# Moving part of the fourth attention's value projections into earlier stages of an eight-core decoder kernel

## What was changed

The values of blocks 0 to 7 are projected earlier: blocks 0 to 4 in the second feed-forward, between the transposes of the third attention's values and the transpose of the expert weights, block 5 ahead of the third attention's layer norm, and 6 and 7 behind its query projection. All key and value projections are plain fp32, and the rounding and the rests are gone. VectorE subtracts the second largest logit. The loads follow: keys' and values' weights come one stage earlier, the query weights one later and to another place, and the last feed-forward's second load also waits for the first four products of the fourth attention.

```diff
+                def less_second(t):
+                    for half in range(2):
+                        l = lg[:, t, half * HALF:(half + 1) * HALF, :]
+                        nc.vector.tensor_tensor(l, l, m2[:, t, :].unsqueeze(1).broadcast_to([P, HALF, O]), ALU.subtract).then_inc(dm, 1)
...
                 two_largest(0)
                 two_largest(1)
+                less_second(0)
                 mix(0)
+                less_second(1)
                 mix(1)
...
-                eng.wait_ge(*b_in)
-                for t in range(T):
-                    eng.wait_ge(tm, 2 * t + 1)
-                    for half in range(2):
-                        l = lg[:, t, half * HALF:(half + 1) * HALF, :]
-                        nc.gpsimd.tensor_tensor(l, l, m2[:, t, :].unsqueeze(1).broadcast_to([P, HALF, O]), ALU.subtract).then_inc(dm, 1)
...
+                for b in range(EARLY3_IN_L1):
+                    values3_early_scalar(ss, b)
...
                     values_turn(n)
+                for b in range(EARLY3_IN_L1):
+                    values3_early_tensor(b)
...
+                for b in range(EARLY3_IN_L1, EARLY3 - 2):
+                    values3_early_scalar(ss, b)
                 ln_scalar(eng, 4)
+                values3_early_scalar(ss, EARLY3 - 2)
...
+                for b in range(EARLY3_IN_L1, EARLY3 - 2):
+                    values3_early_tensor(b)
                 ln_tensor(eng, 4)
                 xnT_ready(eng, 4)
-                eng.wait_ge(vt_cp, CTILES // VFILL)
                 project(QU, xnT, a2_wq)
+                for b in range(EARLY3 - 2, EARLY3):
+                    values3_early_tensor(b)
...
-                weights3_rest(gs.eng)
-                context3_rest(gs.eng, FIRST3)
                 for b in range(KEYS3_BETWEEN):
                     keys3_gpsimd(gs, b)
-                    context3_rest(gs.eng, b + SLOTS3)
...
-                weights3_round(eng)
-                context3_round(eng, FIRST3)
                 at = {2: [(turned, 0)], 3: [(silu, 0)], 6: [(hidden_turned, 0), (silu, 1)], 8: [(hidden_turned, 1)]}
                 for b in range(KEYS3_BETWEEN):
                     keys3_scalar(ss, b)
-                    context3_round(eng, b + SLOTS3)
...
+        EARLY3 = 8
+        a3_wk, a3_wv, early_val, a3_wo = W3([KB, G3 * P]), W3([KB, G3 * P]), W3([EARLY3, G3 * P]), W3([H3, D])
...
-        a3_in = load(4, sem("a3_weights"), (a3_wk, d["a3_wk"]), (a3_wv, d["a3_wv"]), (a3_wq, d["a3_wq"]))
-        a3_out_in = load(5, sem("a3_out_weights"), (a3_wo, d["a3_wo"]), order=0)
+        a3_in = load(3, sem("a3_weights"), (a3_wk, d["a3_wk"]), (a3_wv, d["a3_wv"]))
...
+        a3_kT, a3_wq, late_val = K3([G3, CT]), K3([KB, H3 * P]), K3([CTILES - EARLY3, G3 * P])
+        a3_out_in = load(5, sem("a3_out_weights"), (a3_wo, d["a3_wo"]), (a3_wq, d["a3_wq"]), order=0)
...
-        def project3(to, b, w, w_high, w_low):
-
-            if FIRST3 <= b <= LAST3:
-                nc.tensor.wait_ge(rests3, RESTS3 + parts3_step(b))
-            for kb in range(KB):
-                if FIRST3 <= b <= LAST3:
-                    m = three(to, (x3_h[b % SLOTS3][:, kb, :], ctxT_r[:, kb, columns3(b)]), (w_high[:, kb, :], w_low[kb]), kb == 0, kb == KB - 1)
-                else:
-                    m = nc.tensor.matmul(to, ctxT[:, kb, columns3(b)], w[:, kb, :], start=kb == 0, stop=kb == KB - 1)
+                m = nc.tensor.matmul(to, ctxT[:, kb, columns3(b)], w[:, kb, :], start=kb == 0, stop=kb == KB - 1)
             return m
...
-            if b < CTILES - LATE:
+            if EARLY3 <= b < CTILES - LATE:
                 values3_tensor(b, V3B)
...
+        EARLY3_BANKS = (5, 6, 5, 6, 5, 6, 0, 1)
+
+        def values3_early_tensor(b):
+
+            if b == 0:
+                nc.tensor.wait_ge(*a3_in)
+                nc.tensor.wait_ge(vt_cp, CTILES // VFILL)
+            after(nc.tensor, v3_cp, b - 1)
+            project3(ps[:, EARLY3_BANKS[b], :], b, a3_wv).then_inc(v3m, 1)
+
+        def values3_early_scalar(ss, b):
+            values3_scalar(ss, b, EARLY3_BANKS[b])
...
                     sp.wait_ge(v3_cp, CTILES)
+                    sp.wait_ge(A3_PRODUCTS, EARLY3 // 2)
```

More of the change, by code:

```diff
@@ L88, in build @@
         xnT = sb("xnT", [P, KB, TOK])
-        with nc.sbuf_tensor("ctxT", [P, KB, CT], F32) as ctxT:
-            pass
-        ctxT_r = sb("ctxT_r", [P, KB, CT], F32R)
+        ctxT = sb("ctxT", [P, KB, CT])
         ident = sb("ident", [P, P])
@@ L385, in build @@
         EXPERT_ROUNDED, EXPERT_PARTS, VECTOR_PARTS = sem("experts_rounded"), sem("experts_rests"), sem("vector_parts")
-        SPLIT3_PARTS = 11
         def experts(name, k, weights, down, take_in, take, small_after, NB, E, act_scale, biased, done, blocks_done, between,
@@ L725, in l3_ffn @@
             return experts("m3", 7, (wab, first), (w2, second), take, carve(C, SPLIT_WORDS, C_WORDS), 6.5, NB, 9, 1.0, False, 1, 16, None,
-                           carve(C_r, 0, SPLIT_WORDS), (17 + SPLIT3_PARTS, 16 + SPLIT3_PARTS, 3), True)
+                           carve(C_r, 0, SPLIT_WORDS), (17, 16, 3), True)
         def l1_attention():
@@ L949, in l1_attention @@
             return tensor, scalar, vector, gpsimd
+        EARLY3_IN_L1 = 5
         def l1_ffn():
@@ L1515, in scalar @@
                 last.then_inc(qp, 1)
+                values3_early_scalar(ss, EARLY3 - 1)
                 eng.wait_ge(zeroed, 3)
@@ L1833, in l2_ffn @@
             return tensor, scalar, vector, gpsimd
-        A3_QUERIES = sem("a3_queries")
+        A3_QUERIES, A3_PRODUCTS = sem("a3_queries"), sem("a3_products")
         H3, G3 = 16, 4
@@ L1840, in build, with a3_val @@
         W3 = carve(B, 0, B_WORDS)
-        a3_wk, a3_wv, a3_wq, a3_wo = W3([KB, G3 * P]), W3([KB, G3 * P]), W3([KB, H3 * P]), W3([H3, D])
-        a3_in = load(4, sem("a3_weights"), (a3_wk, d["a3_wk"]), (a3_wv, d["a3_wv"]), (a3_wq, d["a3_wq"]))
-        a3_out_in = load(5, sem("a3_out_weights"), (a3_wo, d["a3_wo"]), order=0)
+        EARLY3 = 8
+        a3_wk, a3_wv, early_val, a3_wo = W3([KB, G3 * P]), W3([KB, G3 * P]), W3([EARLY3, G3 * P]), W3([H3, D])
+        a3_in = load(3, sem("a3_weights"), (a3_wk, d["a3_wk"]), (a3_wv, d["a3_wv"]))
         assert W3.at[0] - H3 * D == A3_LATE_AT
         K3 = carve(C, 0, C_WORDS)
-        a3_kT, a3_val = K3([G3, CT]), K3([CTILES, G3 * P])
+        a3_kT, a3_wq, late_val = K3([G3, CT]), K3([KB, H3 * P]), K3([CTILES - EARLY3, G3 * P])
+        a3_out_in = load(5, sem("a3_out_weights"), (a3_wo, d["a3_wo"]), (a3_wq, d["a3_wq"]), order=0)
+        def a3_val(b):
+            return early_val[:, b, :] if b < EARLY3 else late_val[:, b - EARLY3, :]
         a3_qT = K3([BATCH, H3, ROWS])
@@ L1854, in build @@
         w3_ok = VECTOR_PARTS
[L1857 to L1873, removed]
         def columns3(b):
             return slice(b * P, (b + 1) * P)
[L1878 to L1889, removed]
-            for kb in range(KB):
-                last = nc.gpsimd.tensor_tensor(wv_l[kb], a3_wv[:, kb, :], wv_h[:, kb, :], ALU.subtract)
-            last.then_inc(rests3, 1)
-        def context3_round(eng, b):
-            if FIRST3 <= b <= LAST3:
-                after(eng, v3m, b - SLOTS3 + 1 if b - SLOTS3 >= FIRST3 else 0)
-                nc.scalar.activation(x3_h[b % SLOTS3], ctxT[:, :, columns3(b)], ACT.Copy).then_inc(rounded3, 1)
@@ L1900, in context3_rest, with project3 @@
-        def context3_rest(eng, b):
-            if FIRST3 <= b <= LAST3:
-                eng.wait_ge(rounded3, ROUNDED3 + parts3_step(b))
-                nc.gpsimd.tensor_tensor(ctxT_r[:, :, columns3(b)], ctxT[:, :, columns3(b)], x3_h[b % SLOTS3], ALU.subtract).then_inc(rests3, 1)
-        def project3(to, b, w, w_high, w_low):
-            if FIRST3 <= b <= LAST3:
-                nc.tensor.wait_ge(rests3, RESTS3 + parts3_step(b))
-            for kb in range(KB):
-                if FIRST3 <= b <= LAST3:
-                    m = three(to, (x3_h[b % SLOTS3][:, kb, :], ctxT_r[:, kb, columns3(b)]), (w_high[:, kb, :], w_low[kb]), kb == 0, kb == KB - 1)
-                else:
-                    m = nc.tensor.matmul(to, ctxT[:, kb, columns3(b)], w[:, kb, :], start=kb == 0, stop=kb == KB - 1)
+        def project3(to, b, w):
+            for kb in range(KB):
+                m = nc.tensor.matmul(to, ctxT[:, kb, columns3(b)], w[:, kb, :], start=kb == 0, stop=kb == KB - 1)
@@ L1941, in keys3_tensor @@
                 after(pe, k3_read, b - 1 if b == CTILES - LATE + 2 else b)
-            m = project3(ps[:, keys3_bank(b), :], b, a3_wk, wk_h, [wk_l[:, kb, :] for kb in range(KB)])
+            m = project3(ps[:, keys3_bank(b), :], b, a3_wk)
             m.then_inc(k3m, 1)
-            if b < CTILES - LATE:
+            if EARLY3 <= b < CTILES - LATE:
                 values3_tensor(b, V3B)
@@ L1953, in values3_tensor @@
             after(nc.tensor, v3_cp, b)
-            m = project3(ps[:, bank, :], b, a3_wv, wv_h, wv_l)
+            m = project3(ps[:, bank, :], b, a3_wv)
```

(12 more changed lines are left out.)

## What the kernel has to compute

```python
# second feed-forward: per token and output, the two largest of 8 logits
logits = (h @ router_w.T + router_b).reshape(T, O, E)
probs = softmax(logits); w, sel = top_k(probs, 2); w = w / sum(w)
c = zeros((T, E)).at[t_idx, sel].add(w)
final = einsum('te,teo->to', c, einsum('th,eoh->teo', h, expert_w) + expert_b)
...
# fourth attention: 16 query heads, 4 key and value heads of 128
q = (hidden_states @ Wq).reshape(B, S, 16, 128)
k = (encoder_hidden_states @ Wk).reshape(B, S_enc, 4, 128)
v = (encoder_hidden_states @ Wv).reshape(B, S_enc, 4, 128)
q, k = rms_norm(q, q_norm_w), rms_norm(k, k_norm_w)
probs = softmax(einsum('bqhd,bkhd->bhqk', q, k) * scale)
out = einsum('bhqk,bkhd->bqhd', probs, v).reshape(B, S, 2048) @ Wo
```

## Baseline

| what | value |
|---|---|
| median of 3 runs | 572.21 us (569.32 to 574.33) |
| the profiled execution, its own time | 573.97 us |
| its span (slowest core, core 1) | 572.2 us |
| spans of all cores | 562.4 to 572.2 us |
| PE busy | 450.6 us (79%) |
| DVE busy | 365.3 us (64%) |
| ACT busy | 278.6 us (49%) |
| POOL busy | 258.1 us (45%) |
| second feed-forward | about 157 to 217 us |
| third attention, up to its scores | about 217 to 236 us |
| third feed-forward | about 350 to 409 us |
| granted TensorE clock, 190 to 206, 206 to 216, 222 to 240 us | 0.59, 0.63, 0.59 of full speed |
| granted TensorE clock, 376 to 411 us | 1.00 |

### Its profile

How to read it: one execution, slowest core, us unless ns; L and a number is a source line. 1 busy time by engine, 2 the same in 40 slices (tenths; PEclk the granted TensorE clock), 3 DMA queues, 4 the chain that set the end, 5 groups by cost and what they waited for, 6 DMA issues and landing times.

```text
span 572.2 us, 8893 instructions; the slowest of 8 cores (562.4 to 572.2 us)
## 1 busy us (share of the span) xinstructions
PE 450.6 (79%) x3241; PEld 308.3 (54%) x3241; DVE 365.3 (64%) x749; ACT 278.6 (49%) x574; POOL 258.1 (45%) x304
## 2 busy tenths in 40 slices
PE   1997999988578284577888748697989899957996
PEld 0553788855433132123433434465649589847895
DVE  3345677765889984588998935869423254036776
ACT  1675364534300320699898846466652455123451
POOL 3555265322203500188787734878662200033782
PEclk9999899988789757577665766899999957986998
DMA  7990000049100006899999983000250130000000
GB/s 218 302 301 10 0 1 1 2 141 302 73 1 1 0 0 207 320 161 178 189 165 175 183 134 147 0 1 1 78 235 2 27 139 1 1 0 1 1 2 19
DMA packets 74707, 53.19 MB, mean 93 GB/s; under 512 B 69829, under 2 KB 70901, under 8 KB 72616
## 3 DMA queue, kind: packets, MB, share of 16 engines
q1 hardware_dynamic: 74664, 52.63, 37.5%
HBM read 35.58 MB, written 0.26 MB: 63 GB/s over the span
## 4 chain that ended last, share of the span: by engine, by line
PE 48%; DVE 22%; POOL 9%; issue 8%; DMA 8%; ACT 4%; SPq 1%; POOLq 0%; DVEq 0%
PE ps L382 11%; DMA arena_c<-arena_b 4%; PE ps L2170 3%; POOL arena_b L1432 3%; DMA arena_b<-arena_b 3%; PE ps L1243 3%; PE ps L2132 2%; PE ps L2178 2%; PE ps L671 2%; PE ps L1312 2%; PE ps L331 2%; PE ps L2150 2%; DVE xn L169 2%; PE ps L1112 2%; PE ps L1104 1%
## 5 line engine op out<-in xcount | busy, mean ns | idle before, releaser
L1481 DVE TENSOR_SCALAR_CACHE_REDUCE arena_a<-ps,arena_c 128x1024 bf16<-128x1024 f32 x64 | 84.1, 1314 | 11.2 <-PE ps L1567 5.2
L1530 ACT ACTIVATE arena_a<-ps,arena_c 128x1024 f32<-128x1024 f32 x64 | 76.7, 1198 | 1.2 <-DVE arena_a L1481 1.2
L382 PE MATMUL ps<-arena_c_r 128*128 128x256 f32 (+1 forms) x378 | 70.4, 330 | 0.9 <-DVE arena_c_r L563 0.9
L1567 PE MATMUL ps<-arena_c 128*128 128x512 bf16 x128 | 55.2, 538 | 14.1 <-ACT arena_a L1530 12.0
L382 PEld LDWEIGHTS ps<-arena_c_r 128*128 128x128 f32 x378 | 55.5, 208 | 6.0 <-DVE arena_c_r L563 1.1
L150 POOL TENSOR_SCALAR var_e<-bn_mv 128x2 f32<-128x2 f32 x8 | 1.5, 191 | 112.4 <-DVE bn_mv L162 112.4
L1432 POOL TENSOR_SCALAR arena_b<-arena_a,arena_c 128x1024 f16<-128x1024 f32 x32 | 35.8, 1119 | 3.3 <-POOL arena_c L1427 0.4
L1432 POOL TENSOR_SCALAR arena_b<-arena_a 128x1024 f16<-128x1024 f32 x32 | 33.4, 1044 | 2.5
L1581 PEld LDWEIGHTS ps<-arena_c 128*128 128x128 f16 x512 | 28.9, 102 | 3.8 <-issue 3.2
L1581 PE MATMUL ps<-arena_c 128*128 128x16 f16 x512 | 30.6, 172 | 0.0
L461 POOL TENSOR_TENSOR arena_b_r<-arena_a,arena_b_r 128x512 fp32r<-128x512 f32 x16 | 21.2, 1327 | 20.4 <-ACT arena_b_r L451 19.6
(11 more groups left out here) (324 smaller groups left out, 1113.0 us busy)
## 6 DMA issues: line engine op xcount, KB each, us to landing
arena_a<-in_m_wa SPq DMA_DIRECT2D x1, 2176.0 KB, 9.1
arena_a<-in_m_wb SPq DMA_DIRECT2D x1, 2176.0 KB, 13.9
arena_b<-in_m_w SPq DMA_DIRECT2D x1, 2176.0 KB, 8.1
ctxT<-in_ctxT SPq DMA_DIRECT2D x1, 2048.0 KB, 12.4
arena_a<-in_m_wa SPq DMA_DIRECT2D x1, 2048.0 KB, 18.1
arena_a<-in_m_wb SPq DMA_DIRECT2D x1, 2048.0 KB, 23.8
arena_a<-in_m_w SPq DMA_DIRECT2D x1, 2048.0 KB, 28.7
arena_a<-in_ctx SPq DMA_DIRECT2D x1, 2048.0 KB, 10.4
```

The costliest lines, as they stand in the source:

```text
L382: m = nc.tensor.matmul(to, a, b, start=start and n == 0, stop=stop and n == 2, **kw)
L1481: nc.vector.tensor_scalar(scaled, score(i, half), nsq[:, j, h:h + 1], start, ALU.mult, ALU.min, accum_out=bias[:, i % 2, half:half + 1]).t ...
L1530: nc.scalar.activation(part(n, half, ex), score(n, half), ACT.Exp, scale=sq[:, j, h:h + 1], bias=bias[:, n % 2, half:half + 1], accum_out= ...
L1567: m = nc.tensor.matmul(score(n, half)[:, b * BANK:(b + 1) * BANK], a2_qT[:, h, j * P:(j + 1) * P], a2_kT[:, h // 2, (2 * half + b) * BANK: ...
```

## A guess before measuring

Bounds: VectorE in the second feed-forward, a chain through the query projection, GpSimd then VectorE in the third feed-forward. Terms 2.5 + 2.7 + 1.5 + 3 + 4 + 1, given as about 14.5 us less: 558 us, range 549 to 566 us.

## Measured

The kernel now needs 1.3% less time.

The changed kernel takes 562.74 us (median of 20 runs, 560.92 to 569.02), the kernel before on the same chips 571.83 us (20 runs). The ratio is 0.9866, with a 95% interval of 0.9843 to 0.9888: faster by 1.3%, which is 7.7 us of 572.

What follows compares the result with a forecast made beforehand.

Steps and rivals of the forecast that it cites:

- VectorE's subtraction: Second feed-forward: about 7.5 us of stretched VectorE operations go, four added passes cost about 5 us; net 2.5 us gained.
- TensorE's pause filled: Second feed-forward: five value projections fill TensorE's 10 us idle gap, last 12 expert matmuls run at full clock, 2.7 us less.
- The query projection: Query projection ahead of the third attention: about 1.5 us less.
- The third feed-forward: Third feed-forward: 3 us from the layer norm, 4 us from GpSimd's time, 1 us from TensorE's projections.
- The 3 us of the layer norm: Third feed-forward: rests no longer stretch the layer norm's two passes, 3.72 us where 0.75 us is usual; 3 us gained.
- The 4 us for GpSimd's time from 360 to 376 us: Third feed-forward: GpSimd busy 15.16 of 16 us, VectorE only 10.88; without the rests some 4 us go.
- TensorE's lesser work in that stage: Third feed-forward: blocks 2 to 7 save 1.1 us each, 8 to 10 cost 0.6 each, mostly hidden by VectorE; 1 us.
- The way to the other side: Low-clock early projections delay expert-weight and query transposes by 9 us, shorter key loop awaits GpSimd: 575 us; slower by over 1%: 0.03.

## Afterwards

### Why the prediction was right, and which of its terms were not

The main cause of the measured outcome is work taken off GpSimd, where it ran beside VectorE on or next to the chain. With the plain projections and VectorE's subtraction but the values left in their old place, the kernel took 0.9875 of the time before (0.9844 to 0.9906); the full change took 0.9866 (0.9843 to 0.9888). By stages, the plain projections alone gave 4.2 us in the third feed-forward (59.4 to 55.2 us), and the subtraction on VectorE gave 2.3 us in the second (61.5 to 59.2 us): 6.5 of the 7.7 us that the ratio means. Moving the values changed where time is spent and hardly how much: with the values moved too, the second feed-forward fell by another 3.1 us (59.2 to 56.1) and the stretch ahead of the scores by 1.1 us, and the third feed-forward rose by 2.5 us (55.2 to 57.7). The stages were read in one execution of each kernel, the ratios in several.

That GpSimd's work is the cause, and not the form of the matmuls, was seen by giving it back: with the plain projections alone and GpSimd's subtractions of the rests put back, with results that nobody reads, the third feed-forward took 59.0 us instead of 55.2, and the kernel 0.9975 of the time before (0.9944 to 1.0007).

The prediction was 558 us, with a range of 549 to 566 us, from terms that it adds up to 14.5 us and that make 14.7. The direction and the range held at 562.7 us; of the terms some 8 us came, about half. The range held because it was wide: the largest term, 8 us for the third feed-forward, failed. Point by point:

- **VectorE's subtraction, 2.5 us forecast.** Right. Four stretched operations were to go against four added passes. The passes took 2.35 us a tile, 4.7 us in all, and the mask that took 2.57 us beside GpSimd takes 0.42. The stage gained 2.3 us from it with the values unmoved. That VectorE is held for as long as GpSimd's operation lasts (2.57 us beside one of about 2.53 us) is what the rows show. The Trainium skill, page "SBUF — State Buffer", section "SBUF: two separate sides", says of the pair of ports that the two engines share that it is "an exclusive lock, not a bandwidth split"; the rows agree.
- **TensorE's pause filled, 2.7 us forecast for the expert matmuls.** Right in mechanism and size: 2.5 us. The last 12 expert matmuls went from 7.90 to 5.42 us, and with the five projections left out they took 7.69 us again, so that less work made the stage 1.5 us longer. It is so on seven cores: one core of the kernel before had run them in 5.42 us after the same pause. What the prediction had not seen is that the term hangs on the first: with the subtraction back on GpSimd the projections still ran, but the wait behind them grew from 0.57 to 3.01 us, the matmuls took 8.24 us, and the stage 61.1 us, almost all of the 61.5 us before.
- **The query projection, 1.5 us forecast.** 1.1 us came ahead of the scores, but only 0.3 us of it in the query projection (3.78 to 3.51 us); the rest lies in the transposes before and behind it. Nor does it come from the five projections: with them left out the stretch took 18.3 us in the median all the same (16.8 to 19.1 us by core), and 19.4 us with no values moved. It comes with blocks 5 to 7, which no run moved alone.
- **The third feed-forward, 3 + 4 + 1 us forecast.** This is the step that failed: 8 us were forecast and 1.7 us came. Two errors are in it. The first is the size. The 3 us of the layer norm came, 3.72 to 0.75 us for its two passes. The 4 us for GpSimd's time from 360 to 376 us did not: with everything at its best, plain projections and a full clock, layer norm to first gate operation went from 26.4 to 21.6 us, 4.8 us for both terms instead of 7. Of these 3.5 us lie ahead of GpSimd's first operation on the keys and only 1.3 us between it and the gate matmuls (14.8 us before, 13.4 us with the values unmoved), although two subtractions of 1.7 us each left the chain there. GpSimd's normalisation of a block's keys stays on the chain, at 1.6 to 2.05 us an operation beside VectorE's passes over 2,048 columns where it takes about 1.0 us alone. I had taken the idle time of VectorE for time that the rests cost. The second error is the clock. The prediction counted on TensorE's clock where TensorE gets work, and did not ask what it would do where TensorE loses work. With the values gone TensorE was busy 4.6 of 8 us there, was granted 0.79 where the kernel with the values unmoved had 1.00, and on core 1 the gate and value matmuls on the chain took 2.95 instead of 1.74 us: 23.3 us in the median instead of 21.6. Four projections that nobody reads brought it back to 21.6 us on the four cores that were granted 1.00 up to the gate operation; the other four, at 0.76 to 0.83, took 23.1 to 24.7 us.
- **TensorE's lesser work in that stage, the 1 us in the sum.** It did not come: first gate operation to last hidden quantisation took 22.3 us before and after. At the end TensorE sets the pace, blocks 8 to 10 in plain form need 3.46 instead of 2.84 us for keys and values, and last hidden quantisation to next layer norm went from 10.8 to 11.3 us (12.1 to 12.2 us on three cores).
- **The way to the other side**, early projections at a low clock that hold up the transposes. It did not come in the profiled execution of the changed kernel: the expert weights' transpose did wait for the projections, without harm, since VectorE was still at the second tile. It did come on one die in the execution with the four unread projections, where cores 4 to 7 were granted 0.81 in the second feed-forward. There the five projections took 11.87 us instead of 8.82 (core 4) and stood on the chain, and second mix sum to fourth layer norm took 14.1 to 14.4 us, against 9.5 to 9.7 us on cores 0 to 3. The 9 us of the prediction were too many; some 4.6 us came.

What stays open: how often cores are granted 0.81 in the second feed-forward. From 178 to 183 us two to six cores had it in five of the eight kernels' profiled executions. With only the plain projections in, and no values moved, the six cores that had it needed 11.4 to 11.5 us from second mix sum to fourth layer norm. So with such a clock the moved values, at 14.1 to 14.4 us, cost time where they were to save it. How often that happens in the timed runs the traces do not tell. What the new places of the loads are worth alone was not tried; every kernel but the one before has them. Also the one that took 0.9975 has them, which speaks for little.

### What to carry to other kernels

Moving matmuls into a pause pays twice, and is paid for twice: the place that gets them keeps the clock, the place that loses them may lose it, and with it every matmul on the chain there. Read the granted clock at both ends before moving, on every core and not on one. And an elementwise operation on GpSimd beside VectorE is priced by what it does to VectorE: here a subtraction that VectorE does in 2.35 us a tile cost it more on the other engine, and subtractions whose results nobody read cost 3.8 us.

### What the runs showed of the hardware

- A VectorE operation of 0.42 us took 2.55 to 2.57 us beside a GpSimd subtraction of about 2.5 us, and the other way round GpSimd's operation on keys took 2.05 instead of 1.04 us beside a VectorE pass.
- A pause of TensorE of 3.01 us between two matmul groups was followed by matmuls at 0.69 us each, and one of 0.57 us by matmuls at 0.45 us, same shape and same stage. It is not so on every core: core 0 of the kernel before paused for 10.32 us, ran four of these matmuls in 3.78 us, paused for 0.74 us and ran the next 12 at 0.45 us each, where the other seven cores, core 1 after the same pauses (10.33 and 0.74 us), stayed slow and needed 12.0 to 12.8 us for the stretch instead of 9.5.
- Beside the two levels of 1.2 and 2.4 GHz (granted 0.50 and 1.00) a third was seen, with TensorE busy: in the execution with the four unread projections 0.81 on cores 2 and 3 from 350 to 366 us, and on all four cores of a die in the second feed-forward, where 12 matmuls took 6.59 us instead of 5.42. The Trainium skill, page "TensorE: Matmul & The Clock Gate", section "Seeing it yourself", speaks of a peak-current limiter that takes a whole die to 13/16 of the clock. The 0.81 is that figure. That only two cores of a die showed it, while cores 0 and 1 were granted 1.00 and 0.90 in the mean from 350 to 358 us, does not fit a limit for the whole die at every moment.
